# VectorE's loop of the messages begins 32 instructions later in its program

## The edit

At the end of VectorE's part of l3s stand 32 drains, each an instruction that waits until VectorE's earlier ones have finished. They run once. All that follows in VectorE's program lies 32 instructions later; its text is the same.

```diff
 EPS = 1e-5
+PLACE = 32
 W = NB * D
...
                 def _(dve):
                     for q in range(Q):
                         products.take(dve, q)
+                    for _ in range(PLACE):
+                        dve.drain()
             ph.end()
         with nc.Fori(0, STEPS) as step:
```

## What the kernel has to compute

```python
out = jax.nn.relu(n_feat @ lin0_w.T + lin0_b)
h = out
eh = jax.nn.relu(e_feat @ en1_w.T + en1_b)
w_e = (eh @ en2_w.T + en2_b).reshape(-1, D, D)
for _ in range(STEPS):
    msg = jnp.einsum('ei,eio->eo', out[src], w_e)
    agg = jax.ops.segment_sum(msg, dst, num_segments=n_nodes) + conv_bias
    m = jax.nn.relu(agg)
    h = _gru_cell(m, h, gru_wih, gru_whh, gru_bih, gru_bhh)
    out = h
```

## Where the time went without the edit

| | |
|---|---|
| median of 3 runs | 40,615.63 us (40,596.07 to 40,623.32) |
| the profiled execution | 40,631.44 us, span 40,629.7 us |
| VectorE (DVE) busy | 28,494.0 us, 70% of the span |
| TensorE (PE) busy | 29,840.0 us, 73% |
| GpSimd (POOL) busy | 30,984.9 us, 76% |
| ScalarE (ACT) busy | 11,324.5 us, 28% |
| VectorE, sum of products (L1753), 10,560 times | 12,791.0 us, 1,211 ns each |
| VectorE, products of 16 columns (L1765), 10,560 times | 7,185.7 us, 680 ns each |
| instruction queue q14, whole run | 1,731 packets, 14.18 MB |

### Profiler output for the unedited kernel

One profiled execution on the slowest core, in us unless ns is written; L12 is line 12 of the kernel. 1 busy time (PEld: TensorE's weight loads), 2 busy tenths in 40 slices (PEclk: granted clock), 3 DMA queues, 4 the chain that ended last, 5 costly groups with the idle time before them and its releaser, 6 DMA issues. The chain is left out here.

```text
span 40629.7 us, 515794 instructions
## 1 busy us (share of the span) xinstructions
PE 29840.0 (73%) x99425; PEld 18157.9 (45%) x99426; DVE 28494.0 (70%) x63440; ACT 11324.5 (28%) x26426; POOL 30984.9 (76%) x31499
## 2 busy tenths in 40 slices
PE   5333356555743333999999999999999999999998
PEld 5333334454743333444444444444444444444444
DVE  7434433322643333999899989998999899989998
ACT  0000011111100000444444444444444444444443
POOL 1777777675057676888788878887888788878887
PEclk8555566555555555999999999999999999999999
DMA  1220022212200101111111111111111111111111
GB/s 47 47 48 23 23 64 81 50 27 44 63 19 14 14 14 20 45 45 46 42 46 45 45 43 46 45 45 43 45 46 45 43 45 45 46 42 46 45 45 41
DMA packets 1367356, 1682.92 MB, mean 41 GB/s; under 512 B 847196, under 2 KB 1012047, under 8 KB 1252303
## 3 DMA queue, kind: packets, MB, share of 16 engines
q1 hardware_dynamic: 664232, 1115.69, 8.4%
q0 software_dynamic: 669696, 495.09, 7.9%
q10 hardware_dynamic: 31680, 57.69, 0.4%
HBM read 1393.98 MB, written 274.47 MB: 41 GB/s over the span
## 5 line engine op out<-in xcount | busy, mean ns | idle before, releaser
L1703 PE MATMUL l3m_p_w<-en,l3m_hid 128*128 128x512 f32 x42240 | 21544.7, 634 | 1666.0 <-DVE l3m_prod L1769 1569.2
L1753 DVE TENSOR_REDUCE l3m_xg<-l3m_prod 128x32 f32<-128x1024 f32 x10560 | 12791.0, 1211 | 70.0 <-issue 55.8
L1625 POOL DMA_INDIRECT l3m_xg<-wide_table,l3m_mt x10560 | 10340.9, 979 | 2394.2 <-issue 1989.2
L1634 POOL TENSOR_TENSOR l3m_prod<-l3m_rest,l3m_xg 128x384 f32<-128x384 f32 x10560 | 10659.9, 1009 | 1054.3 <-ACT l3m_rest L1680 879.4
L1703 PEld LDWEIGHTS l3m_p_w<-en,l3m_hid 128*128 128x128 f32 x42240 | 7440.5, 196 | 7347.7 <-issue 5408.2
L1680 ACT COPY l3m_rest<-l3m_p_w 128x384 f32<-128x384 f32 x10560 | 5049.7, 478 | 13573.3 <-PE l3m_p_w L1703 13524.7
L1765 DVE TENSOR_TENSOR l3m_prod<-l3m_p_w,l3m_xg 128x512 f32<-128x512 f32 x10560 | 7185.7, 680 | 1869.9 <-issue 1502.2
L1715 PEld LDWEIGHTS l3m_p_sum<-l3m_xg,l3m_apart 128*125 128x125 f32 x21120 | 4057.8, 192 | 5262.7 <-issue 3480.4
L1668 ACT ACTIVATE l3m_apart<-iota_lo,l3m_mt 128x125 f32<-128x125 f32 x10560 | 4240.1, 402 | 0.7 <-DMA l3m_mt<-dst_meta 0.6
L1715 PE MATMUL l3m_p_sum<-l3m_xg,l3m_apart 128*125 128x64 f32 x21120 | 3535.7, 250 | 23.0 <-DVE l3m_xg L1753 23.0
L857 POOL DMA_INDIRECT l2a_xg<-table,l2a_mt x1760 | 1676.1, 952 | 2059.5 <-DMA l2a_mt<-dst_meta 1501.5
(11 more groups left out here) (328 smaller groups left out, 21316.0 us busy)
## 6 DMA issues: line engine op xcount, KB each, us to landing
l3m_hid<-hid_t SPq DMA_DIRECT2D x660, 1024.0 KB
l3m_xg<-wide_table,l3m_mt POOLq DMA_INDIRECT x10560
hid_t<-l_hid SPq DMA_DIRECT2D x110, 1024.0 KB, 4.0
order_src_bk<-dst_bucket SPq DMA_DIRECT2D x52, 808.0 KB
order_dst_bk<-src_bucket SPq DMA_DIRECT2D x52, 808.0 KB
by_dst<-order_src_empty SPq DMA_DIRECT2D x28, 1071.0 KB, 24.5
l_rec<-by_dst SPq DMA_DIRECT2D x110, 272.0 KB, 4.4
l_xg<-table,l_mt POOLq DMA_INDIRECT x1760, 2.4
```

Source lines behind the costliest of these rows:

```text
L1625: pool.indirect_dma_start(xg[s][:, j, 0:2 * D], None, wide_table[:, :], bass.IndirectOffsetOnAxis(ap=mt[s][:, j, 0:1].bitcast(I32), axis=0 ...
L1634: pool.tensor_tensor(o_i(prod[j % RING][:, OWN:HD]), o_i(rest[j % RING][:, :]), state_of(s, j, REST), ALU.mult).then_inc(pooled, 1)
L1703: ins = pe.matmul(p_w[j % 2][:, c * 512:(c + 1) * 512], hid[s][:, j * P:(j + 1) * P], en2[:, c * 512:(c + 1) * 512], start=True, stop=True)
L1753: dve.tensor_reduce(xg[s][:, j, 2 * D:3 * D], o_i(prod[j % RING][:, :]), AX, ALU.add).then_inc(msgs, 1)
```

## Timing with the edit

The edit saved 1.8% of the run time.

The kernel takes 39,865.7 us (39,858.1 to 39,877.1, 8 runs) against 40,611.3 us of the kernel before in the same comparison: ratio 0.9817, 95% interval 0.9806 to 0.9827. It is faster by 746 us, a little under half of the 1,606 us that were forecast. The profiled execution has a span of 39,848.3 us.

A forecast was written before the change was run, and what follows sets the result against it. The prediction took VectorE to set the loop's pace: 40,616 - 1,502 (gap) - 200 (matrix waits) + 6 (drains) + 90 (branch) = 39,010 us, between 38,800 and 40,670.

The forecast's parts named there:

- the gap is code fetched again: At VectorE's loop branch: code refetched each iteration, about five 8 KB packets, makes a 4.7 us wait, 1,502.2 us in all.
- 32 instructions can push the loop into the next block: If VectorE's loop begins near a block's end, it covers one block fewer and stays; otherwise the gap stays, 40,622 us.
- VectorE sets the pace: In the loop TensorE waits for VectorE, which runs a tile's four operations back to back; removing the gap saves 1,502 us.
- some 200 of the 259 us of waiting for TensorE's matrices go too: TensorE idles during VectorE's gap, delaying its next matrices; some 200 of VectorE's 259.1 us of such waits go.
- about 90 for the branch: At VectorE's loop branch, a branch without the gap still costs something, about 90 us, taken off the gain.
- the drains cost nothing to speak of: The 32 drains run once, at an assumed 0.2 us each, adding about 6 us.
- A second gap per iteration: VectorE's loop end slides over one more block boundary: another 4.7 us in 324 iterations, 42,140 us; slower by over 0.2%: 0.21.

## Review

### Why the prediction was right about the gap and wrong about its worth

**The main cause, outright.** VectorE's loop of 301 instructions lay over four fetch blocks of 128 instructions, packets of 8,192 bytes, and was fetched again in every iteration. Moved on by 32 instructions it lies over three and stays in place: the 1,502 us in which VectorE waited for nothing that the profile shows are gone, and the instruction queue's packets fall from 1,731 to 141. Of the 1,422 us that VectorE saves from one tile's sum to the next tile's multiplication, 665 come back as a later start of the sum, because GpSimd, at 2.17 us per tile, now sets the pace: so the kernel gained 746 us.

**The step that the gap is code fetched again, and that 32 instructions can push the loop into the next block, so that it covers one block fewer.** Right, and tested: 128 drains, which put the loop at the same place in a block as no drains, took 40,626.6 us like the kernel before, at a ratio of 1.000 (0.9991 to 1.0010), with 1,732 packets; 96 drains, with the loop still within three blocks, took 39,876.4 us, like the 32. That the loop began where 32 instructions help was luck: the rows that the prediction had do not show its place in a block, and it gave a faster kernel a chance of 0.45. The place was read from the built program afterwards.

**The step that VectorE sets the pace, running back to back, so that the 1,502 us go whole from the kernel's time.** This is the step that failed. Before, VectorE needed 2.05 us per tile and GpSimd 2.17, and GpSimd kept up only because it worked on while VectorE stood at the branch. Its timeline in the kernel before says so; VectorE is idle there from 30,035.4 to 30,040.0 us:

```profile
30032.74 1.01 POOL L1634 TENSOR_TENSOR l3m_prod<-l3m_rest,l3m_xg 128x384 f32<-128x384 f32 x1
30033.91 0.98 POOL L1625 DMA_INDIRECT l3m_xg<-wide_table,l3m_mt  x1 [0.16 <-issue]
30034.90 1.01 POOL L1634 TENSOR_TENSOR l3m_prod<-l3m_rest,l3m_xg 128x384 f32<-128x384 f32 x1
30036.07 0.98 POOL L1625 DMA_INDIRECT l3m_xg<-wide_table,l3m_mt  x1 [0.16 <-issue]
30037.07 1.00 POOL L1634 TENSOR_TENSOR l3m_prod<-l3m_rest,l3m_xg 128x384 f32<-128x384 f32 x1
30038.23 0.98 POOL L1625 DMA_INDIRECT l3m_xg<-wide_table,l3m_mt  x1 [0.16 <-issue]
30039.23 1.00 POOL L1634 TENSOR_TENSOR l3m_prod<-l3m_rest,l3m_xg 128x384 f32<-128x384 f32 x1
```

An iteration took 71.76 us before, in the mean from first multiplication to first multiplication, and GpSimd needs 32 x 2.167 = 69.3 us for one. So no more than 2.4 us per iteration were to be had, some 780 us in 324 iterations, and a sum made that way would have given about 39,830 us. After, an iteration takes 69.37 us, GpSimd's pace. The same stands in GpSimd's products, on the pages before and after (busy us, mean ns, idle us before them):

```profile
L1634 POOL TENSOR_TENSOR l3m_prod<-l3m_rest,l3m_xg 128x384 f32<-128x384 f32 x10560 | 10659.9, 1009 | 1054.3 <-ACT l3m_rest L1680 879.4
...
L1637 POOL TENSOR_TENSOR l3m_prod<-l3m_rest,l3m_xg 128x384 f32<-128x384 f32 x10560 | 10674.1, 1011 | 280.8 <-ACT l3m_rest L1683 93.7
```

GpSimd's own waiting ahead of its products, 1,054 us before, is down by 774 us, about what the kernel gained. That GpSimd is what holds VectorE was tested by moving one of its 12 columns per tile to VectorE: with the 32 drains the kernel then took 39,162.4 us, some 700 us less although VectorE's own work grew, and without the drains 40,712.8 us, 87 us more than before.

**The step that some 200 of the 259 us of waiting for TensorE's matrices go too, less about 90 for the branch.** The first term was right, though the profile's total hides it (259.1 us before, 256.5 after): the 240 us that VectorE waited at the third and fourth tile of an iteration, behind the gap, are gone. They belonged to the gap by way of TensorE's clock. In the iteration shown TensorE stood idle for 4.57 us, to 30,040.95 us, and its granted clock was half, 1.2 GHz, from 30,039.0 to 30,045.8 us (a stretch and its length, busy us of the five engines, then granted clock, DMA share and GB/s):

```profile
30030.00:30039.00 9.00, 6.38 (x21) 3.24 (x19) 5.43 (x11) 3.82 (x9) 8.29 (x9) 1.00 0.41 133
30039.00:30045.80 6.80, 4.85 (x7) 2.27 (x8) 5.14 (x11) 0.78 (x2) 4.58 (x6) 0.50 0.08 16
30046.00:30100.00 54.00, 54.00 (x162) 27.58 (x161) 53.84 (x105) 25.59 (x61) 49.19 (x51) 1.00 0.14 35
```

A tile's four matmuls took 3.78 us there, against 1.98 us at full clock, 2.4 GHz, just ahead of the gap, and the third and fourth tile's multiplications start 0.13 us behind the end of their matrices. From 15,300 us on the trace holds 337 stretches of half clock before and 19 after. The second term was too small: 237 us of waiting at the loop's first multiplication, 0.73 us per iteration, is what the branch still costs with the drains alone. The profile names TensorE for it, but these matrices were done 2.2 us earlier, and the multiplication starts 0.04 us behind the last of VectorE's register instructions that follow the branch.

**The step that the drains cost nothing to speak of.** Right: 128 of them, run once, are within the comparison's 0.1% of none. The 0.2 us assumed for each is not what the trace shows: the 32 start 0.04 us apart and take 1.6 us in all.

**A second gap per iteration as the way to a slower kernel.** It did not come about. By the count of blocks a loop of 301 instructions covers three or four of 128, and the kernel before already had the four.

### What to carry to other kernels

A wait for "issue" that comes once per iteration at a loop's first instruction, with packets in the instruction queue at the same rhythm, was here code that does not stay in place; count the loop's instructions against the fetch blocks, and move or shorten it. Before booking an idle gap of the leading engine as gain, work out each other engine's own time for the same iteration: the gain ends at the slowest of them, and an engine that works through the gap is the first suspect. And look for the pair of changes: here the drains bring 746 us and the shift of a column costs 87 by itself, but together they bring 1,464.

### What the runs showed of the hardware

The order of fetches was not expected. Times of the instruction queue's packets in one iteration of the kernel before, each of 8,192 bytes, beside VectorE's branch, as the trace holds them:

```
30033.87  VectorE: branch back
30036.59  packet
30038.45  VectorE: first instruction of the loop
30039.10  packet
30046.73  packet
30075.53  packet
30103.69  packet
30105.42  VectorE: branch back
```

From the branch to the next instruction VectorE stands for 4.58 us. The last gaps of 28 us are the time of about 128 instructions (9.4 per tile of 2.05 us). The third, fourth and fifth packet of an iteration start 37, 168 and 293 instructions into the loop. If each is called for as long ahead of its start as the first one, 2.7 us or some 12 instructions, the calls lie near instructions 27, 155 and 283, where the loop's blocks end by the built program. So we read the five packets as the loop's four blocks and one more, the one behind its end, which is called for shortly before the branch. If the block ahead always takes a place, four places hold a loop of three blocks and not one of four; that is the reading which all four positions bear out (101 instructions into a block, twice: fetched again; 5 and 69: not), but how the places are given out was not measured. Four packets of 8,192 bytes are 32 KiB. The Trainium skill, Runtime: NRT & Kernel Launch, instruction fetch mechanics, has that total for most engines other than TensorE, and this reading of the trace agrees with it; the block of 16 KiB that it has is not what the packets and the run with 128 drains show.

Register loads do not make the gap: the same load of 16 registers takes 1.10 us at the loop's start and 1.13 us in its middle (30,071.89 us), where VectorE's operations do not pause. (With the drains they pause for 0.2 us there, 70.6 us in all.)
